# Turned maxima of the third attention in another PSUM bank, behind the closing product; the sixth expert's outputs by tile

### Which function is being tuned?

```python
# attention, H = 16 heads of D = 32, 256 queries, 64 keys, for each of 16 batches
q = einsum('bsc,hcd->bhsd', ln(x), wq); k, v = (einsum('btc,hcd->bhtd', ln(ctx), w) for w in (wk, wv))
a = softmax(einsum('bhsd,bhtd->bhst', q, k) * D ** -0.5, axis=-1)
o = einsum('bhst,bhtd->bhsd', a, v).transpose(0, 2, 1, 3).reshape(16, 256, 512)
x_out = x + o @ li1_w + li1_b                     # "o", the closing product
x_out + gelu(ln(x_out) @ li2_w + li2_b) @ li3_w + li3_b
# experts: each token goes to its best of 8, up to 640 rows each
hdn = relu(buf @ w1 + b1); eout = hdn @ w2 + b2   # for each expert
out = x + eout[idx, safe_pos] * top_prob
```

### What was edited?

In the third attention the transposes of the maxima leave the ring and write the unused columns of bank 5 (`turned`), with semaphores of their own (`nm_full`, `nm_out`). TensorE runs them in the same slot as before, but as the last work of it, behind the closing product; ScalarE copies them out last in that slot too. They wait for the copy of the weighted values out of banks 4 and 5 (`num_out`). In the experts, tile by tile now begins with the sixth of the eight experts (`TILED = E - 3`, counted from 0 this is number 5); VectorE handles its first two tiles before it makes the low half of the last expert's tokens, and the other three behind that.

```diff
--- before.py
+++ after.py
@@ -1917,7 +1917,8 @@
 
 
     U, G, D = 8, 4, 32
-    SLOT = {"v": -7, "z": -13, "nm": -3, "o": 21, "k": -10, "q0": -9, "q1": -9}
+    SLOT = {"v": -7, "z": -13, "o": 21, "k": -10, "q0": -9, "q1": -9}
+    TURNED = {"nm": -3}
     COPIED = {**SLOT, "v": -6}
     SCORES, VALUES, MAXIMA, FIRST_MAXIMA = {0: 0, 1: 1}, {0: 2, 1: 4}, -5, -4
     BANKS = (4, 5)
@@ -1968,6 +1969,7 @@
         self.pro_full, self.pro_a, self.pro_v, self.high = sem("pro_full"), sem("pro_a"), sem("pro_v"), sem("high")
         self.c_low = sem("c_low")
         self.max_full, self.max_done = sem("max_full"), sem("max")
+        self.nm_full, self.nm_out = sem("nm_full"), sem("nm_out")
         self.st_full, self.exp_done, self.av_done, self.num_out = sem("st_full"), sem("exp"), sem("av"), sem("num")
         self.rden_done, self.rb_there, self.oT_ready = sem("rden"), sem("rb"), sem("oT")
         self.offset_made, self.offset_there = sem("offset_made"), sem("offset_there")
@@ -2101,10 +2103,6 @@
                     values = self.halves["wv"][y][:, :].rearrange("p (i a d) -> p i a d", a=2, d=self.D)[:, :, a, :]
                     inst = t.matmul(bank[half, 0:T], cT[x][:, n, :], values, start=(x == 1 and y == 0), stop=(x == 2),
                                     skip_group_check=True)
-        elif part == "nm":
-            t.wait_ge(self.max_done, 2 * (n + 1))
-            for i in range(2):
-                inst = t.transpose(bank.bitcast(F16)[:, i * P:i * P + P], self.nm[:, i, :], self.pr.ident16[:, :])
         else:
             if n == 0:
                 t.wait_ge(self.offset_there, 2)
@@ -2117,6 +2115,25 @@
                     inst = t.matmul(bank[:, i * P:i * P + P], self.oT[n % 2][:, g, i * P:i * P + P], self.w["li1"][:, g, :],
                                     start=False, stop=(g == self.G - 1), skip_group_check=True)
         inst.then_inc(self.pro_full, 1)
+
+    def turned(self):
+
+        return self.pr.psum[:, self.BANKS[1], T:T + P].bitcast(F16)
+
+    def tensor_turn(self, n):
+        t = self.nc.tensor
+        t.wait_ge(self.max_done, 2 * (n + 1))
+        if n:
+            t.wait_ge(self.num_out, 2 * n)
+            t.wait_ge(self.nm_out, n)
+        for i in range(2):
+            inst = t.transpose(self.turned()[:, i * P:i * P + P], self.nm[:, i, :], self.pr.ident16[:, :])
+        inst.then_inc(self.nm_full, 1)
+
+    def scalar_turn(self, n):
+        a = self.nc.scalar
+        a.wait_ge(self.nm_full, n + 1)
+        a.activation(self.nmT[n % 2][:, :], self.turned(), ACT.Copy).then_inc(self.nm_out, 1)
 
     def tensor_max(self, n):
 
@@ -2148,7 +2165,7 @@
                     t.matmul(to(i, j), self.KT[n % 2][x][q, 2 * e + i, :], self.QT[n % 2][y][q, 2 * e + i, :],
                              start=(i + x + y == 0), stop=False, skip_group_check=True)
         if e == 0:
-            self.tensor_drained(("nm", n))
+            t.wait_ge(self.nm_out, n + 1)
         for i in range(2):
             for j in range(4):
                 q = slice(D * j, D * j + D)
@@ -2196,6 +2213,8 @@
             self.tensor_values(n, e)
         for use in self.parts(s, self.SLOT):
             self.tensor_projection(use)
+        for _, n in self.parts(s, self.TURNED):
+            self.tensor_turn(n)
 
 
     def vector_normed(self, n, k):
@@ -2220,7 +2239,7 @@
         v = self.nc.vector
         v.wait_ge(self.max_full, n + 1)
         if n:
-            v.wait_ge(self.pro_full, self.ring.full(("nm", n - 1)))
+            v.wait_ge(self.nm_full, n)
         for i in range(2):
             v.tensor_reduce(self.nm[:, i, :].rearrange("p (j r) -> p j r", r=32)[:, :, 0:self.G],
                             self.pr.psum[:, 0:4, i * T:i * T + T].rearrange("p j (g k) -> p j g k", g=self.G), X, ALU.max,
@@ -2302,8 +2321,6 @@
                          ACT.Copy).then_inc(self.high, 1)
         elif part == "v":
             a.activation(self.V[n % 2][:, :, :].rearrange("p i d -> p (i d)"), bank[:, 0:T], ACT.Copy).then_inc(self.pro_a, 1)
-        elif part == "nm":
-            a.activation(self.nmT[n % 2][:, :], bank.bitcast(F16)[:, 0:T], ACT.Copy).then_inc(self.pro_a, 1)
         else:
             if n:
                 a.wait_ge(self.xo_done, n)
@@ -2332,6 +2349,8 @@
             self.scalar_values(n, e)
         for use in self.parts(s, self.COPIED):
             self.scalar_projection(use)
+        for _, n in self.parts(s, self.TURNED):
+            self.scalar_turn(n)
 
 
     def gpsimd_unnormed(self, n):
@@ -2683,6 +2702,7 @@
     xT_full, xT_out, numbered = pr.sem("m_xT_full"), pr.sem("m_xT_out"), pr.sem("m_numbered")
     h_full, h_out, y_full, y_out, y_ready = (pr.sem("m_" + x) for x in ("h_full", "h_out", "y_full", "y_out", "y_ready"))
     stored = [pr.sem(f"m_stored{i}") for i in range(2)]
+    TILED = E - 3
 
 
     def sync_tokens(n):
@@ -2709,7 +2729,7 @@
                 r.sync_first(n + 2)
             if n + 1 < E:
                 if n:
-                    nc.sync.wait_ge(y_out, n)
+                    nc.sync.wait_ge(y_out, signal_of(n - 1, CT - 1))
                 r.sync_second(n + 1)
             if n + 3 < E:
                 sync_tokens(n + 3)
@@ -2745,13 +2765,13 @@
 
     def out_of(n, t):
 
-        if n >= E - 2:
-            return psum[:, ((6, 7, 0, 1, 6), (2, 3, 4, 5, 0))[n - E + 2][t], 0:C]
+        if n >= TILED:
+            return psum[:, ((6, 7, 6, 7, 6), (6, 7, 0, 1, 6), (2, 3, 4, 5, 0))[n - TILED][t], 0:C]
         return psum[:, 6 + t // 4, (t % 4) * P:(t % 4) * P + P]
 
     def signal_of(n, t):
 
-        return n + 1 if n < E - 2 else E - 2 + CT * (n - E + 2) + t + 1
+        return n + 1 if n < TILED else TILED + CT * (n - TILED) + t + 1
 
     def tensor_outputs(n, t):
         p, out = n % 2, out_of(n, t)
@@ -2760,14 +2780,16 @@
                 nc.tensor.wait_ge(y_out, signal_of(n - 1, CT - 1))
             nc.tensor.wait_ge(second_in, 32 * (n + 1))
             nc.tensor.wait_ge(h_out, 4 * (n + 1))
+        if n == TILED and t >= 2:
+            nc.tensor.wait_ge(y_out, signal_of(n, t - 2))
         if t == CT - 1 and n >= E - 2:
 
             nc.tensor.wait_ge(y_out, signal_of(E - 2, 0 if n == E - 2 else 2))
         for k in range(K4):
             inst = nc.tensor.matmul(out, hT[p][:, k, t * P:t * P + P], w2[p][:, k, :],
-                                    start=(k == 0 and (t % 4 == 0 or n >= E - 2)), stop=(k == K4 - 1),
+                                    start=(k == 0 and (t % 4 == 0 or n >= TILED)), stop=(k == K4 - 1),
                                     skip_group_check=True)
-        if t == CT - 1 or n >= E - 2:
+        if t == CT - 1 or n >= TILED:
             inst.then_inc(y_full, 1)
 
     def tensor_program():
@@ -2823,11 +2845,11 @@
         for t in range(CT):
             vector_gated(n, t)
 
-    def vector_last_outputs(n):
+    def vector_last_outputs(n, tiles):
         p = n % 2
         nc.vector.wait_ge(gated, 2 * n + 2)
         nc.vector.wait_ge(stored[p], 80 * (n // 2))
-        for t in range(CT):
+        for t in tiles:
             nc.vector.wait_ge(y_full, signal_of(n, t))
             nc.vector.tensor_tensor(ys[p][:, t, :], out_of(n, t), b2[p][:, :], ALU.add).then_inc(y_out, 1)
             nc.vector.wait_ge(y_out, signal_of(n, t))
@@ -2837,11 +2859,14 @@
         vector_weights(0)
         vector_turn(0)
         for n in range(E + 1):
+            before_turn = 2 if n == TILED + 1 else 0
+            if before_turn:
+                vector_last_outputs(n - 1, range(before_turn))
             if n + 1 < E:
                 vector_weights(n + 1)
                 vector_turn(n + 1)
-            if n >= E - 1:
-                vector_last_outputs(n - 1)
+            if n > TILED:
+                vector_last_outputs(n - 1, range(before_turn, CT))
             elif n:
                 vector_outputs(n - 1)
             if n < E:
```

### What does the profiler show before the change?

One profiled execution on the slowest core, in us unless ns is written; L12 is line 12 of the kernel. 1 busy time (PEld: TensorE's weight loads), 2 busy tenths in 40 slices (PEclk: granted clock), 3 DMA queues, 4 the chain that ended last, 5 costly groups with the idle time before them and its releaser, 6 DMA issues.

```text
span 1364.1 us, 43136 instructions
## 1 busy us (share of the span) xinstructions
PE 1268.4 (93%) x18030; PEld 827.8 (61%) x18030; DVE 973.1 (71%) x2243; ACT 844.6 (62%) x1305; POOL 637.4 (47%) x1087
## 2 busy tenths in 40 slices
PE   6999999998999999899999999989988999898895
PEld 4455555554455554456777777766766666676584
DVE  6788888875566555577888888866657887687243
ACT  3687787876666566657777777755545666542352
POOL 4456655543000102336667676544624654356265
PEclk7899999997999999999999999999989999999998
DMA  8000000000410000000001011012002222122461
GB/s 233 6 3 4 3 3 4 3 4 2 130 49 1 1 1 0 1 2 18 23 30 33 19 33 33 20 33 79 1 6 54 55 49 53 44 89 96 148 173 39
DMA packets 64096, 53.79 MB, mean 39 GB/s; under 512 B 10023, under 2 KB 58155, under 8 KB 63648
## 3 DMA queue, kind: packets, MB, share of 16 engines
q1 hardware_dynamic: 60000, 44.21, 11.7%
q0 software_dynamic: 2816, 6.11, 1.3%
q10 hardware_dynamic: 1088, 0.72, 0.2%
HBM read 20.35 MB, written 14.49 MB: 26 GB/s over the span
## 4 chain that ended last, share of the span: by engine, by line
PE 77%; DVE 12%; issue 4%; ACT 4%; POOL 1%; DMA 1%; SPq 0%; POOLq 0%; DVEq 0%; ACTq 0%
PE psum L1629 7%; DVE a_nm L666 5%; PE psum L1657 4%; PE psum L1289 4%; PE psum L1005 4%; PE psum L1007 4%; PE psum L1006 4%; PE psum L1251 3%; PE psum L2767 3%; PE psum L2117 2%; PE psum L1600 2%; PE psum L578 2%; PE psum L424 2%; PE psum L1641 2%; PE psum L2148 2%
## 5 line engine op out<-in xcount | busy, mean ns | idle before, releaser
L1712 DVE TENSOR_REDUCE b_nm<-psum 128x4 f16<-128x1024 f32 x128 | 156.5, 1223 | 52.3 <-PE psum L1634 51.6
L783 ACT ACTIVATE a_prob<-psum 128x768 f32<-128x768 f32 (+1 forms) x160 | 136.2, 853 | 51.1 <-PE psum L510 49.4
L835 POOL TENSOR_SCALAR_AFFINE_SELECT a_prob<-a_prob 128x512 f32<-128x512 f32 x128 | 84.7, 662 | 109.0 <-ACT a_prob L783 108.8
L666 DVE TENSOR_REDUCE a_nm<-psum 128x4 f16<-128x1024 f32 (+1 forms) x96 | 117.1, 1222 | 25.9 <-PE psum L523 24.8
L171 POOL TENSOR_TENSOR f_ln_rstd<-f_ln_tmp,pow_half 128x4 f32<-128x4 f32 x24 | 24.4, 1018 | 186.5 <-DVE f_ln_tmp L160 186.3
L1139 ACT ACTIVATE xo_sb<-psum,f_w_h_s 128x512 f32<-128x512 f32 x64 | 44.0, 688 | 82.7 <-PE psum L1007 82.6
L1629 PE MATMUL psum<-b_QTh,b_KTh 32*128 32x256 f16 x512 | 70.3, 272 | 7.2 <-DVE b_nm L1712 5.2
L1634 PE MATMUL psum<-b_KTh,b_QTh 32*128 32x256 f16 x512 | 70.6, 273 | 1.2 <-DVE b_nm L1712 1.2
L1634 PE MATMUL psum<-b_KTl,b_QTh 32*128 32x256 f16 x512 | 69.3, 268 | 0.0
L1634 PE MATMUL psum<-b_KTh,b_QTl 32*128 32x256 f16 x512 | 69.3, 268 | 0.0
L1629 PE MATMUL psum<-b_QTh,b_KTl 32*128 32x256 f16 x512 | 69.2, 268 | 0.0
(11 more groups left out here) (470 smaller groups left out, 4464.1 us busy)
## 6 DMA issues: line engine op xcount, KB each, us to landing
f_h_wh<-b_rden SPq DMA_DIRECT2D x64, 128.0 KB, 2.1
f_h_wh<-c_rden SPq DMA_DIRECT2D x128, 64.0 KB, 2.0
expert_in<-empty SPq DMA_DIRECT2D x8, 662.5 KB, 11.0
m_xt<-expert_in SPq DMA_DIRECT2D x7, 662.5 KB, 5.3
m_w<-in_L_ffn_w_dram SPq DMA_DIRECT2D x16, 256.0 KB
x_sb<-in_x_dram SPq DMA_DIRECT2D x8, 256.0 KB, 4.0
f_w_h_w<-in_L_ffn_h_w_dram SPq DMA_DIRECT2D x2, 1024.0 KB, 8.3
out_dram<-m_send SPq DMA_DIRECT2D x8, 256.0 KB, 2.4
```

The lines of the kernel that those rows point to most:

```text
L666: nc.vector.tensor_reduce(out, psum[:, banks, :].rearrange("p i (a b) -> p i a b", a=groups), X, ALU.max, negate=True).then_inc(max_done, 1)
L783: nc.scalar.activation(prob[unit % 5][:, :, 0:width], psum[:, first:first + 2, 0:width], ACT.Exp, scale=SCALE).then_inc(exp_done, 1)
L835: nc.gpsimd.affine_select(out=diagonal, in_=diagonal, compare_op=ALU.is_ge, fill=0.0, base=0, pattern=[[0, 4], [1, P]], channel_multiplier ...
L1712: v.tensor_reduce(self.nm[:, :, :].rearrange("p t (j r) -> p j t r", r=32)[:, 2 * e:2 * e + 2, :, g], self.pr.psum[:, 2:4, :].rearrange("p ...
```

### What were the times without the change?

| what | value |
|---|---|
| time, median of 3 runs | 1374.11 us (1371.72 to 1375.43) |
| profiled execution, time | 1365.83 us |
| profiled execution, span | 1364.1 us |
| mean granted TensorE clock | 0.976 |
| PE busy | 1268.4 us, 93% |
| DVE busy | 973.1 us, 71% |
| ACT busy | 844.6 us, 62% |
| POOL busy | 637.4 us, 47% |
| a steady batch of the third attention (start of the transposes of the maxima to the next, 1061.12 to 1071.55) | 10.43 us |

### What was expected?

The prediction took in-order, nearly gapless TensorE to bound the third attention and GpSimd's back-to-back scatters the end. Its terms, 4.5 + 1.7 = 6.2 us, gave 1367.9 us, between 1363.5 and 1372.5.

### Did it help?

New time over old: 0.9968, so close to no change.

The changed kernel takes 1368.7 us (median of 10 runs, 1364.24 to 1373.26) against 1373.3 us (median of 10 runs, 1370.36 to 1375.81): ratio 0.9968, 95% interval 0.9955 to 0.9982. On 1373.3 us that is 4.4 us less, between 2.5 and 6.2.

The account below looks back on a forecast made before the run.

Parts of the forecast that it names:

- The closing product moves up by the idle time and by the transposes' own place, and the transposes then find all their waits done.: Third attention, TensorE: from the third batch on, the closing product starts 0.61 us plus about 0.12 us earlier; new waits cost nothing.
- Of the 0.73 us won, 0.35 us a batch are left, 4.5 us in 13 batches.: Third attention: ScalarE's copy of the turned maxima (0.38 us) delays the keys' copy, so about 0.35 us a batch reaches the scores.
- The ring of two PSUM banks has one use less, which gives nothing.: Third attention: with one use less in the ring, only k loses a predecessor, which was done in time; no gain counted.
- Behind the chain of copies no other limit is named.: Third attention: the queries' second half waits for ScalarE's copies through VectorE's low half of the keys (0.26 us); nothing further was named.
- Scatters paced by GpSimd end the kernel, so that starting them 1.7 us earlier ends it 1.7 us earlier.: Kernel's end: GpSimd's 1.99 us idle time before the sixth expert's outputs shrinks to 0.31 us of issue, taking 1.7 us off.

### Why was the prediction right in the third attention and wrong in the experts?

The main cause of the 4.4 us is the order on TensorE: the closing product of a batch two back runs while VectorE reduces the maxima, and TensorE's idle time of 0.61 us a batch in front of their transposes is gone. Before, those transposes stood ahead of that product. With the third attention's half of the change alone the kernel took 1369.1 us against 1373.67 us, ratio 0.9966 (0.9949 to 0.9983); with the maxima in their new bank but the transposes ahead of the closing product again it took 1375.95 us, ratio 1.0022 (1.0005 to 1.0040). The move out of the ring of two PSUM banks gains nothing over the whole kernel by itself; the new order with the maxima still in the ring was not tried.

- *The closing product moves up by the idle time and by the transposes' own place, and the transposes then find all their waits done.* Right. In the profile of the changed kernel they start 1.64 us after the reductions' end, without idle time.
- *Of the 0.73 us won, 0.35 us a batch are left, 4.5 us in 13 batches.* The size came out near, with luck: steady batches went from 10.43 to 10.14 us, 3.5 us over 12 steps, and the reductions of all batches take 5.0 us less from first to last. The reason was another. The prediction let ScalarE's copy of the turned maxima take 0.38 us off the gain; in the chain of waits it adds 0.28 us, and 0.58 us reached the keys' low half. Half of that was given back behind it: VectorE's pair of normalising operations now runs beside GpSimd's additions and takes 1.57 us in place of 1.01 us, and TensorE waits for the tokens that follow it. Two runs show it, both with half of the small transfers left out that spread the reciprocals of the softmax sums: with the additions moved away from the pair it took 0.60 us and batches 9.85 us, with the additions in their place 1.56 us and 10.15 us.
- *The ring of two PSUM banks has one use less, which gives nothing.* This was wrong at the start of the stage, and made up for the smaller gain of the steady batches. The second batch comes 8.76 us behind the first in place of 10.24, the other 1.5 us of the 5.0. With the maxima in the new bank but the old order it comes after 9.15 us, so most of that comes with the bank. TensorE's granted clock differs there too, 0.54 of full speed on average from 1008.5 to 1016 us before and 0.77 in the changed kernel; how much of the 1.5 us is the clock's isn't separated.
- *Behind the chain of copies no other limit is named.* There is a second one close behind: the 8 transfers a batch that spread the reciprocals. With GpSimd's additions moved and all transfers in place the pair was as short, but batches of 9.85 us alternated with ones of up to 11.1 us that waited for a transfer, and the time, 1369.47 us, was no better.
- *Scatters paced by GpSimd end the kernel, so that starting them 1.7 us earlier ends it 1.7 us earlier.* This is the step that failed. With the experts' half alone the kernel took 1373.87 us against 1373.67 us, ratio 1.0003 (0.9986 to 1.0020; the forecast 1.7 us would be 0.9988, just inside). The sixth expert's scatters did start 0.30 us behind the fifth's, but GpSimd then waited 4.58 us for the seventh's outputs. The premise came from the one profiled execution of before, whose experts took 88.1 us from their first product to the end. In all seven other traces of this study they took 94.8 to 96.4 us, with the old code (94.8 to 96.1 us in five of them) as with the new (96.2 and 96.4 us): in those TensorE's late products set the end, not GpSimd. The delay is there from the first expert on: from one expert's first scatter to the next one's, up to the fifth expert, it is 9.28 to 9.44 us in all seven, and 8.58 to 8.67 us in that one profile. That the usual executions of the kernel before are like the seven is likely from their times, but none of them was traced. That profiled execution took 1365.83 us, below all three timed runs known by then (1371.72 to 1375.43 us), which should have warned that its end is not the usual one.

So 4.5 + 1.7 = 6.2 us were forecast and 4.4 us measured (2.5 to 6.2): the first term about right in size, partly by luck, the second not to be seen. Why TensorE's products for the experts reach their readers late stays open. No run here takes it away.

On the slower pair the Trainium skill, "SBUF — State Buffer", section "Who interferes with whom", says that VectorE and GpSimd share one pair of ports to SBUF, and that an operation that holds it shuts the other engine out until it ends. The traces fit that, though they don't show the ports: 0.58 to 0.60 us for the pair away from GpSimd's additions, 1.56 to 1.57 us beside two of them.

### What carries over to other kernels?

When an engine waits in order for another's result, look for work in its own queue that needs nothing from that result, and put it in between; then follow the engines that take over the path, since what moves earlier also moves against other engines' work. Here half of what had reached the keys' low half, 0.29 of 0.58 us a batch, went into VectorE operations that now ran beside GpSimd's. Once those were moved apart, the next limit, a round of small transfers, held the batches at 10.33 us on average where 9.85 us were possible.

Before a term is summed from the end of one profile, compare that execution's time with the timed runs: if it lies outside them, the end that it shows may not be the usual one.

### What did the runs show of the hardware?

- VectorE's elementwise product of 128 x 1024 values in SBUF takes 1.21 to 1.22 us in the steady batches of the kernel before, where no GpSimd operation runs beside it, and 1.23 to 1.80 us in the other runs beside GpSimd's additions and products. GpSimd's operation can pay as well: in the run with the additions later and half of the transfers left out, one of its additions takes 1.59 us beside VectorE's product of 1.59 us, while the additions beside the pair of normalising operations in the changed kernel's steady batches keep their 0.72 to 0.73 us. VectorE's two reductions out of PSUM keep 1.21 to 1.23 us each in all traces.
- In seven of eight traces ScalarE and VectorE read the experts' products late, by the records of TensorE, and not only at the end. In the run with the third attention's half alone ScalarE took products recorded up to 1304.08 us at 1306.33 us, at a granted clock of 1.00, and products recorded up to 1342.70 us at 1348.09 us. Whether TensorE paused or its records are early can't be told from these traces. The granted clock was 0.85 of full speed on average from 1340 to 1350 us, a stretch in which TensorE was busy for 3.67 us; in the kernel before's profile it was 1.00 in the same stretch, with 8.94 us busy.
